# Normalising attention in the transposed 32x32 blocks and packing head groups in pairs before the output projection

### Which function is being tuned?

```
x = x + attn(layernorm(x));  x = x + ffn(layernorm(x))
attn: q,k,v = h@Wq.T, h@Wk.T, h@Wv.T; q,k rotated by cos/sin; 16 heads of 16
  memory = sum_s (elu(k)+1) v ;  norm = sum_s (elu(k)+1)
  mem_out = (elu(q)+1) @ memory / ((elu(q)+1) . norm)
  attn    = softmax(q k^T / 4) @ v
  combined = sigmoid(gate) * mem_out + (1-sigmoid(gate)) * attn
  return combined @ Wo.T
ffn:  fwht(silu(x@W1.T) * (x@W3.T)) @ W2.T        # hidden size 1024
```

### What does the change do?

The arithmetic stays in the transposed blocks. `den_cols` and `rden` become `lin_t` and `att_t`, both [128 positions in blocks, 4 groups, 8 blocks, 32 columns], where each block's 32 columns are one strip: 16 outputs, the denominator, 15 of no use. There the factor is one number per partition and block, so it is applied with a broadcast over 16 columns, and only those 16 columns are multiplied and added. The second transpose of the factors is gone. The sum is written so that two groups lie side by side in one block (columns 0 to 15 and 16 to 31), and one block transpose of 256 columns brings a pair back into `att`. Its strips are now full: 16 outputs of the even group and 16 of the odd one.

`project_out` runs once for each pair instead of once for each group, at h=1 and h=4. `wo` is [128, 2, 256], laid out on the host (`by_strip`), loaded with one transfer, and the clearing by POOL is gone. Pair 0 waits for the transpose after u=0; pair 1 for the one after u=2. ACT's copy of the next `lin` waits for an earlier point than before. Semaphores are renamed accordingly (`pack_s` is new, `rden_s` and `wo_zero` are gone).

```diff
-        den_cols = narrow_raw[:, 0:NG * S]
-        rden = narrow_raw[:, NG * S:]
+        lin_t = narrow_raw[:, 0:NG * S].rearrange("p (g k n) -> p g k n", g=NG, n=STRIP)
+        att_t = narrow_raw[:, NG * S:].rearrange("p (g k n) -> p g k n", g=NG, n=STRIP)
-        wo = sb("wo", [P, NG, D])
+        wo = sb("wo", [P, NG // 2, D])
...
-                sp.wait_ge(wo_zero, 1)
-                for j in range(4):
-                    sp.dma_start(wo[STRIP * j:STRIP * j + HD, :, :],
-                                 woT.rearrange("(g j e) n -> j e g n", j=4, e=HD)[j]).then_inc(wo_in, 16)
+                sp.dma_start(wo[:].rearrange("p q n -> p (q n)"), woT).then_inc(wo_in, 16)
...
-                    act.wait_ge(comb_s, NP * b)
+                    act.wait_ge(dencol_s, (NP + 1) * (b - 1) + 1)
...
-            pool.memset(wo[:], 0.0).then_inc(wo_zero, 1)
...
             def norm_linear(b):
-                pool.wait_ge(rden_s, (NP + 1) * b + 1)
-                v = lin.rearrange("p g n -> p (g n)")
-                pool.tensor_tensor(v, v, rden, ALU.mult).then_inc(norm_lin, 1)
+                pool.wait_ge(ginv_s, (NP + 1) * b + 1)
+                v = lin_t[:, :, :, 0:HD].rearrange("p g k n -> p (g k) n")
+                w = ginv_lin[:].rearrange("p g k -> p (g k)").unsqueeze(2).broadcast_to([P, NG * S // STRIP, HD])
+                pool.tensor_tensor(v, v, w, ALU.mult).then_inc(norm_lin, 1)
...
-                dve.transpose(den_cols[:, cols], src.rearrange("p g n -> p (g n)")).then_inc(dencol_s, 1)
+                dve.transpose(turned[:, groups].rearrange("p g k n -> p (g k n)"),
+                              src[:, groups].rearrange("p g n -> p (g n)")).then_inc(dencol_s, 1)
...
-                full = [P, width[1] * width[2], STRIP]
-                dve.transpose(rden[:, cols].rearrange("p (k n) -> p k n", n=STRIP),
-                              ginv[:, groups].rearrange("p g k -> p (g k)").unsqueeze(2).broadcast_to(full)).then_inc(rden_s, 1)
...
-                piece = att[:, gs, :].rearrange("p g n -> p (g n)")
-                dve.tensor_tensor(piece, piece, rden[:, gs.start * S:gs.stop * S], ALU.mult).then_inc(norm_att, 1)
+                count = gs.stop - gs.start
+                pair = gs.start // 2
+                piece = att_t[:, gs, :, 0:HD]
+                scale = ginv[:, gs].unsqueeze(3).broadcast_to([P, count, S // STRIP, HD])
+                dve.tensor_tensor(piece, piece, scale, ALU.mult).then_inc(norm_att, 1)
                 dve.wait_ge(norm_att, NP * b + u + 1)
                 dve.wait_ge(norm_lin, b + 1)
-                dve.tensor_tensor(piece, piece, lin[:, gs, :].rearrange("p g n -> p (g n)"), ALU.add).then_inc(comb_s, 1)
+                packed = att_t[:, 2 * pair].rearrange("p k (g n) -> p g k n", n=HD)
+                dve.tensor_tensor(packed[:, gs.start % 2:gs.start % 2 + count], piece, lin_t[:, gs, :, 0:HD], ALU.add).then_inc(pack_s, 1)
+                if u != 1:
+                    dve.wait_ge(pack_s, NP * b + u + 1)
+                    dve.transpose(att[:, 2 * pair, :], att_t[:, 2 * pair].rearrange("p k n -> p (k n)")).then_inc(comb_s, 1)
...
-            def project_out(b, g):
+            def project_out(b, pair):
-                pe.wait_ge(comb_s, NP * b + (1, 1, 2, 3)[g])
+                pe.wait_ge(comb_s, 2 * b + pair + 1)
                 bank = pv_bank
                 for tt in range(TT):
-                    mm = pe.matmul(bank[:, tt, :], att[:, g, tt * P:tt * P + P], wo[:, g, :],
+                    mm = pe.matmul(bank[:, tt, :], att[:, 2 * pair, tt * P:tt * P + P], wo[:, pair, :],
...
-                    if 1 <= h < 5 and has(r - 1):
-                        project_out(r - 1, h - 1)
+                    if h in (1, 4) and has(r - 1):
+                        project_out(r - 1, h // 4)
...
+    def by_strip(w):
+        return np.ascontiguousarray(np.asarray(w).T.reshape(2, 2, 4, HD, D).transpose(2, 1, 3, 0, 4).reshape(P, 2 * D))
```

More of the change, by code:

```diff
@@ L164, in build @@
         ginv = sb("ginv", [P, NG, S // STRIP])
+        ginv_lin = sb("ginv_lin", [P, NG, S // STRIP])
         gcol = sb("gcol", [P, NG])
@@ L186, in build @@
         (score_ps, rowmax_s, maxT_ps, nm_hi_s, nm_lo_s, maxrow_in, exp_ps, prob_s, pv_group, att_sb, dencol_s,
-         inv_s, ginv_s, rden_s, norm_att, norm_lin, comb_s, wo_ps, x2_s) = [sem(n) for n in (
+         inv_s, ginv_s, norm_att, norm_lin, pack_s, comb_s, wo_ps, x2_s) = [sem(n) for n in (
              "score_ps rowmax_s maxT_ps nm_hi_s nm_lo_s maxrow_in exp_ps prob_s pv_group att_sb dencol_s "
-             "inv_s ginv_s rden_s norm_att norm_lin comb_s wo_ps x2_s").split()]
+             "inv_s ginv_s norm_att norm_lin pack_s comb_s wo_ps x2_s").split()]
         (up_ps, tanh_s, gated_s, hid_s, hid_hi_s, hid_lo_s, down_ps, y_s, y_out) = [sem(n) for n in (
@@ L708, in weights @@
                 groups = slice(0, NG) if use == 0 else PIECES[use - 1]
-                cols = slice(groups.start * S, groups.stop * S)
-                blocks = den_cols[:, cols].rearrange("p (k n) -> p k n", n=STRIP)
                 if use == 0:
                     dve.wait_ge(lin_sb, 2 * (b + 1))
-                    src = lin
+                    src, turned, weight = lin, lin_t, ginv_lin
                     if b == 0:
                         dve.wait_ge(gate_s, 3)
-                    else:
-                        dve.wait_ge(ginv_s, n)
-                        dve.wait_ge(norm_att, NP * b)
+                        dve.wait_ge(wqkv_hi_s, 3)
+                        dve.wait_ge(wqkv_lo_s, 3)
+                    else:
+                        dve.wait_ge(norm_lin, b)
+                        dve.wait_ge(pack_s, NP * b)
                 else:
                     dve.wait_ge(att_sb, NP * b + use)
-                    src = att[:, groups, :]
-                    dve.wait_ge(inv_s, n)
-                dve.transpose(den_cols[:, cols], src.rearrange("p g n -> p (g n)")).then_inc(dencol_s, 1)
+                    src, turned, weight = att, att_t, ginv
+                    dve.wait_ge(comb_s, 2 * b)
+                dve.transpose(turned[:, groups].rearrange("p g k n -> p (g k n)"),
+                              src[:, groups].rearrange("p g n -> p (g n)")).then_inc(dencol_s, 1)
                 dve.wait_ge(dencol_s, n + 1)
@@ L726, in weights @@
                     dve.wait_ge(ginv_s, n)
-                dve.reciprocal(inv[:, groups].rearrange("p g k -> p (g k)"), blocks[:, :, HD]).then_inc(inv_s, 1)
+                dve.reciprocal(inv[:, groups], turned[:, groups, :, HD]).then_inc(inv_s, 1)
                 dve.wait_ge(inv_s, n + 1)
-                if n >= 1:
-                    dve.wait_ge(rden_s, n)
                 gw = gate2[:, 1 if use == 0 else 0, groups]
                 width = [P, groups.stop - groups.start, S // STRIP]
-                dve.tensor_tensor(ginv[:, groups], inv[:, groups], gw.unsqueeze(2).broadcast_to(width), ALU.mult).then_inc(ginv_s, 1)
@@ L734, in weights @@
-                dve.wait_ge(ginv_s, n + 1)
-                if use > 0:
-                    dve.wait_ge(norm_lin, b + 1)
-                full = [P, width[1] * width[2], STRIP]
-                dve.transpose(rden[:, cols].rearrange("p (k n) -> p k n", n=STRIP),
-                              ginv[:, groups].rearrange("p g k -> p (g k)").unsqueeze(2).broadcast_to(full)).then_inc(rden_s, 1)
+                dve.tensor_tensor(weight[:, groups], inv[:, groups], gw.unsqueeze(2).broadcast_to(width), ALU.mult).then_inc(ginv_s, 1)
@@ L1003, in residual_in @@
                     pe.matmul(bank[:, tt, :], ident, xs[:, b, tt, :], start=(tt == 0), stop=False, skip_group_check=True)
-            def project_out(b, g):
-                if g == 0 and b == 0:
-                    pe.wait_ge(wo_in, 64)
-                pe.wait_ge(comb_s, NP * b + (1, 1, 2, 3)[g])
+            def project_out(b, pair):
+                if pair == 0 and b == 0:
+                    pe.wait_ge(wo_in, 16)
+                pe.wait_ge(comb_s, 2 * b + pair + 1)
                 bank = pv_bank
                 for tt in range(TT):
-                    mm = pe.matmul(bank[:, tt, :], att[:, g, tt * P:tt * P + P], wo[:, g, :],
-                                   start=False, stop=(g == NG - 1), skip_group_check=True)
-                if g == NG - 1:
+                    mm = pe.matmul(bank[:, tt, :], att[:, 2 * pair, tt * P:tt * P + P], wo[:, pair, :],
+                                   start=False, stop=(pair == 1), skip_group_check=True)
+                if pair == 1:
                     mm.then_inc(wo_ps, 1)
@@ L1178 @@
         "x": np.ascontiguousarray(L0_attn_hidden_states),
-        "wqT": by_dim(L0_attn_Wq), "wkT": by_dim(L0_attn_Wk), "wvT": turned(L0_attn_Wv), "woT": turned(L0_attn_Wo),
+        "wqT": by_dim(L0_attn_Wq), "wkT": by_dim(L0_attn_Wk), "wvT": turned(L0_attn_Wv), "woT": by_strip(L0_attn_Wo),
         "gate": gates,
```

6 lines of the change are left out of this document (3 added, 3 removed).

### Where does the old version spend its time?

One profiled execution on the slowest core, in us unless ns is written; L12 is line 12 of the kernel. 1 busy time (PEld: TensorE's weight loads), 2 busy tenths in 40 slices (PEclk: granted clock), 3 DMA queues, 4 the chain that ended last, 5 costly groups with the idle time before them and its releaser, 6 DMA issues.

```text
span 232.1 us, 4131 instructions
## 1 busy us (share of the span) xinstructions
PE 198.8 (86%) x1492; PEld 173.0 (75%) x1492; DVE 160.3 (69%) x337; ACT 96.9 (42%) x196; POOL 92.2 (40%) x81
## 2 busy tenths in 40 slices
PE   0585899869997599999998999999689999859894
PEld 0474789745595599977977989778589977649892
DVE  6766786485679977198899774679988364954432
ACT  3373112258730335687003346870124668022331
POOL 8612998744053572336013932520112133012232
PEclk9999999997999799999997999999999999999999
DMA  6977800000450000032400000325000100000101
GB/s 198 385 265 170 232 8 0 0 6 18 127 138 0 0 0 8 3 87 80 113 0 3 0 7 3 90 82 154 0 3 6 45 3 1 0 4 0 47 3 45
DMA packets 12817, 13.55 MB, mean 58 GB/s; under 512 B 1436, under 2 KB 12156, under 8 KB 12796
## 3 DMA queue, kind: packets, MB, share of 16 engines
q1 hardware_dynamic: 11468, 12.10, 17.5%
q10 hardware_dynamic: 1328, 1.19, 2.0%
HBM read 5.71 MB, written 1.05 MB: 29 GB/s over the span
## 4 chain that ended last, share of the span: by engine, by line
PE 49%; issue 24%; DVE 11%; POOL 8%; ACT 3%; DMA 1%; ACTq 1%; POOLq 1%; DVEq 0%
PE score_bank L925 6%; PE exp_bank L943 5%; POOL hid_lo L550 4%; PE exp_bank L1034 4%; PE score_bank L1034 4%; PE down_bank L1056 3%; DVE rowmax_pad L657 3%; PE pv_bank L960 3%; PE pv_bank L1073 3%; PE down_bank L1073 3%; PE misc_bank L993 2%; POOL wide_raw L556 2%; PE exp_bank L1038 2%; PE score_bank L1038 2%; PE down_bank L1060 2%
## 5 line engine op out<-in xcount | busy, mean ns | idle before, releaser
L657 DVE TENSOR_REDUCE rowmax_pad<-score_bank 128x2 f32<-128x512 f32 x64 | 43.1, 686 | 11.6 <-PE score_bank L925 11.5
L550 POOL TENSOR_TENSOR hid_lo<-wide_raw,hid_hi 128x256 fp32r<-128x256 f32 x32 | 23.8, 745 | 66.6 <-ACT hid_hi L409 66.6
L376 ACT ACTIVATE prob<-exp_bank 128x512 f32<-128x512 f32 x64 | 36.8, 601 | 15.5 <-PE exp_bank L943 15.1
L925 PE MATMUL score_bank<-k_stack,q_stack 128*128 128x256 f32 x128 | 32.2, 341 | 9.5 <-DVE rowmax_pad L657 8.1
L925 PEld LDWEIGHTS score_bank<-k_stack,q_stack 128*128 128x128 f32 x128 | 22.1, 200 | 13.0 <-DVE rowmax_pad L657 7.6
L943 PE MATMUL exp_bank<-q_stack,k_stack 128*128 128x256 f32 x128 | 26.2, 305 | 2.4 <-DMA q_stack<-nmT_lo 1.3
L943 PEld LDWEIGHTS exp_bank<-q_stack,k_stack 128*128 128x128 f32 x128 | 18.9, 193 | 9.8 <-ACT prob L376 5.4
L765 DVE SCALAR_TENSOR_TENSOR wide_raw<-wide_raw,score_bank 128x256 f32<-128x256 f32 x16 | 6.7, 419 | 22.3 <-ACT wide_raw L403 22.3
L1012 PE MATMUL pv_bank<-wo,att 128*128 128x256 f32 x64 | 16.7, 385 | 2.7 <-DVE att L750 2.7
L1056 PE MATMUL down_bank<-w_hi,hid_hi 128*128 128x256 f32 x64 | 17.5, 296 | 1.4 <-ACT hid_hi L409 1.4
L388 ACT ACTIVATE xs<-pv_bank 128x512 f32<-128x512 f32 x4 | 2.4, 597 | 36.0 <-DVE stats L621 36.0
(11 more groups left out here) (130 smaller groups left out, 519.2 us busy)
## 6 DMA issues: line engine op xcount, KB each, us to landing
q_stack<-part_hi SPq DMA_DIRECT2D x16, 128.0 KB
k_stack<-part_hi SPq DMA_DIRECT2D x14, 128.0 KB
xs<-in_x SPq DMA_DIRECT2D x4, 256.0 KB, 3.3
wide_raw<-in_w1T SPq DMA_DIRECT2D x1, 1024.0 KB, 8.4
wide_raw<-in_w3T SPq DMA_DIRECT2D x1, 1024.0 KB, 10.5
prob<-in_w2T SPq DMA_DIRECT2D x1, 1024.0 KB, 12.8
q_stack<-part_lo SPq DMA_DIRECT2D x8, 128.0 KB
out_y<-xs SPq DMA_DIRECT2D x8, 128.0 KB, 1.8
```

Source lines behind the costliest of these rows:

```text
L376: act.activation(prob[:, h % 8], exp_bank[h % 2][:], ACT.Exp, scale=SCALE).then_inc(prob_s, 1)
L550: pool.tensor_tensor(hid_lo[:, n % 3, :], ffn_work[n % 3], hid_hi[:, n % 3, :].bitcast(F32), ALU.subtract).then_inc(hid_lo_s, 1)
L657: dve.tensor_reduce(rowmax[:, h, :], score_bank[h % 2][:], AX.X, ALU.max).then_inc(rowmax_s, 1)
L925: mm = pe.matmul(bank[:, tt, :], q_stack[:, h, tt * P:tt * P + P], k_stack[:, h, :], start=True, stop=True)
```

### What were the times without the change?

| | |
|---|---|
| median of three runs | 236.3 us |
| lowest, highest | 234.07, 237.19 us |
| the profiled execution | 234.01 us |
| its span in the trace | 232.1 us |
| PE, PEld busy | 198.8 us (86%), 173.0 us (75%) |
| DVE busy | 160.3 us (69%) |
| ACT, POOL busy | 96.9 us (42%), 92.2 us (40%) |
| mean granted PE clock | 0.978 of full |

### What happened to the run time?

The kernel now needs 1.0% less time.

| | before | changed |
|---|---|---|
| median of 20 runs each, alternating | 235.71 us | 232.94 us |
| lowest, highest | 232.58, 237.19 | 229.96, 235.15 |
| ratio, 95% interval | | 0.9897, 0.986 to 0.9935 |
| profiled execution, its span | 234.01, 232.1 us | 233.38, 231.3 us |
| PE, DVE, POOL busy | 198.8, 160.3, 92.2 us | 193.3, 146.0, 86.2 us |

The changed kernel is 1% faster, which is inside the 2% that the prediction named. The ratios in this document leave out every execution more than 1.5% above the fastest of its kernel, so they can differ from the quotient of the medians beside them. PE lost 5.5 us of busy time, DVE 14.3 and POOL 6.0, and the kernel 2.4 to 2.8 us.

A forecast was written before the change was run, and what follows sets the result against it. DVE's chain was taken to bound the round starts, PE's back-to-back work the rest. Terms -2.4 - 0.8 - 0.3 - 0.3 + 0.7 = -3.1 us, from the median 236.3 to 233.2 us; range 229.0 to 236.6.

The forecast's parts named there:

- the 2% that the prediction named: Whole kernel: smallest difference from no change a measurement can tell, 4.7 us; a result within it got chance 0.75.
- the clock's term: Round 3: one more PE stretch at 1.2 GHz after less PE work, +0.7 us, bounds 0 to 1.6.
- PE's half costs nothing and gives nothing: Output projection, rounds 1 to 4: 8 us of PE work removed, almost none on the path, edit costed at nothing.
- DVE's combine: Combine pieces in round 4: u=0 falls to 2.4 us, u=1 to 1.45, u=2 to 1.85; 8.2 us become 5.7.
- the third rival: DVE's product and sum: strided halves cost like full blocks, so only -1.3 us, 235.0; chance 0.14.
- POOL's overlap: Round 4, u=0: the sum may meet POOL's operation and wait, losing 0.5 us of the 2.4 us gain.
- Where DVE's gain is lost: Rounds 1 to 3: DVE waits for PE's scores, so only -0.3, -0.3 and -0.8 us count; round 4 counts fully, -2.4.
- the second rival: Rounds 1 to 4: four more half-clock stretches cost 6.4 us against 3.8 saved, +2.6, 238.9 us; chance 0.09.

The follow-up runs named there:

- filled kernels: Both kernels with useless matrix products of 128x256 added where PE waits: 232.77 us for the kernel before, 229.08 us for the changed one.
- filled kernel before: Kernel before with 88 useless matrix products added at the places where PE waits in rounds 0 to 4: 232.77 us, ratio 0.9926.
- filled changed kernel: Changed kernel with 118 useless matrix products added where PE waits in rounds 0 to 4: 229.08 us, ratio 0.9787 to the kernel before.
- fillers in round 4 alone: Changed kernel with useless matrix products in round 4 only, 7 before pair 1 and 10 before the transposes: 231.16 us, ratio 0.9864.
- fillers in rounds 0 to 3 alone: Changed kernel with useless matrix products where PE waits in rounds 0 to 3, none in round 4: 230.10 us, ratio 0.978.
- the first run: Kernel before with the output projection of head groups 1 and 2 left out, DVE's work unchanged: 235.71 us against 236.13, ratio 0.9999.
- the second run: Changed kernel with four more projection products in each round, so PE has its old work and DVE the new combine: 233.53 us, ratio 0.9882.
- the last two of the first four runs: Kernel before without the normalising product L747: for the last batch only, 233.69 us (0.9902); for batches 0 to 2, u=0 and u=1, 235.65 us (0.9992).
- the first four experiments: Kernel before without half the projection (0.9999); changed kernel with old PE work (0.9882); kernel before without L747 in the last batch (0.9902) or the others (0.9992).

### Why was the prediction right?

The median was put at 233.2 us and came at 232.94; the mechanism was right for DVE and PE, and the clock's term was misplaced and too small. That the number came so close has luck in it: the forecast was 3.1 us below a median of 236.3, and 2.8 us below one of 235.71 was measured. The filled kernels allow the sum to be read term by term, because in them the clock hardly interferes. The first row below is DVE's last step of the row maxima in round 0, the others are the layer norm statistics of rounds 1 to 4 and the last sum. In the filled kernel before:

```profile
47.37 0.28 DVE L756 SCALAR_TENSOR_TENSOR nmT_lo<-pv_bank,nmT_hi 32x128 fp32r<-32x128 f32 x1 [1.55 <-ACT nmT_hi L365]
74.41 0.75 DVE L621 BATCH_NORM_STATS2 stats<-pv_bank 128x6 f32<-128x256 f32 x2
119.83 0.75 DVE L621 BATCH_NORM_STATS2 stats<-pv_bank 128x6 f32<-128x256 f32 x2
163.87 0.76 DVE L621 BATCH_NORM_STATS2 stats<-pv_bank 128x6 f32<-128x256 f32 x2
203.84 0.76 DVE L621 BATCH_NORM_STATS2 stats<-pv_bank 128x6 f32<-128x256 f32 x2 [1.22 <-PE pv_bank L1020]
228.26 0.75 DVE L774 TENSOR_TENSOR xs<-xs,down_bank 128x256 f32<-128x256 f32 x2 [1.85 <-PE down_bank L1068]
```

And in the filled changed kernel:

```profile
46.30 0.28 DVE L754 SCALAR_TENSOR_TENSOR nmT_lo<-pv_bank,nmT_hi 32x128 fp32r<-32x128 f32 x1 [1.55 <-ACT nmT_hi L363]
72.99 0.75 DVE L619 BATCH_NORM_STATS2 stats<-pv_bank 128x6 f32<-128x256 f32 x2
118.11 0.75 DVE L619 BATCH_NORM_STATS2 stats<-pv_bank 128x6 f32<-128x256 f32 x2
161.36 0.76 DVE L619 BATCH_NORM_STATS2 stats<-pv_bank 128x6 f32<-128x256 f32 x2
199.04 0.76 DVE L619 BATCH_NORM_STATS2 stats<-pv_bank 128x6 f32<-128x256 f32 x2 [1.22 <-PE pv_bank L1018]
223.49 0.75 DVE L772 TENSOR_TENSOR xs<-xs,down_bank 128x256 f32<-128x256 f32 x2 [1.87 <-PE down_bank L1066]
```

| stretch | filled before, us | filled changed, us | difference | predicted |
|---|---|---|---|---|
| to the statistics of round 1 | 27.04 | 26.69 | -0.35 | -0.3 |
| round 1 to round 2 | 45.42 | 45.12 | -0.30 | -0.3 |
| round 2 to round 3 | 44.04 | 43.25 | -0.79 | -0.8 |
| round 3 to round 4 | 39.97 | 37.68 | -2.29 | -2.4 |
| round 4 to the last sum | 24.42 | 24.45 | +0.03 | 0 |

Together -3.70 us, predicted -3.8. These are two single executions, so agreement to 0.1 us in each row is more than they can promise. (The 1.07 us in the first rows, ahead of any combine, isn't the change: over all the profiles this moment lies from 46.50 to 47.37 in the variants of the kernel before and from 46.15 to 47.49 in those of the changed one.)

The same instructions in the unfilled kernel before (204.70 is in the earlier trace rows) and the unfilled changed kernel:

```profile
46.50 0.28 DVE L756 SCALAR_TENSOR_TENSOR nmT_lo<-pv_bank,nmT_hi 32x128 fp32r<-32x128 f32 x1 [1.55 <-ACT nmT_hi L365]
74.53 0.76 DVE L621 BATCH_NORM_STATS2 stats<-pv_bank 128x6 f32<-128x256 f32 x2
120.66 0.75 DVE L621 BATCH_NORM_STATS2 stats<-pv_bank 128x6 f32<-128x256 f32 x2
164.72 0.76 DVE L621 BATCH_NORM_STATS2 stats<-pv_bank 128x6 f32<-128x256 f32 x2
229.06 0.75 DVE L774 TENSOR_TENSOR xs<-xs,down_bank 128x256 f32<-128x256 f32 x2 [1.85 <-PE down_bank L1060]
```

```profile
47.49 0.28 DVE L754 SCALAR_TENSOR_TENSOR nmT_lo<-pv_bank,nmT_hi 32x128 fp32r<-32x128 f32 x1 [1.55 <-ACT nmT_hi L363]
75.52 0.74 DVE L619 BATCH_NORM_STATS2 stats<-pv_bank 128x6 f32<-128x256 f32 x2
121.43 0.75 DVE L619 BATCH_NORM_STATS2 stats<-pv_bank 128x6 f32<-128x256 f32 x2
164.70 0.76 DVE L619 BATCH_NORM_STATS2 stats<-pv_bank 128x6 f32<-128x256 f32 x2
227.91 0.75 DVE L772 TENSOR_TENSOR xs<-xs,down_bank 128x256 f32<-128x256 f32 x2 [1.86 <-PE down_bank L1058]
```

What half clock costs is the unfilled time less the filled one:

| stretch | before: unfilled, filled | cost | changed: unfilled, filled | cost |
|---|---|---|---|---|
| to the statistics of round 1 | 28.03, 27.04 | 0.99 | 28.03, 26.69 | 1.34 |
| round 1 to round 2 | 46.13, 45.42 | 0.71 | 45.91, 45.12 | 0.79 |
| round 2 to round 3 | 44.06, 44.04 | 0.02 | 43.27, 43.25 | 0.02 |
| round 3 to round 4 | 39.98, 39.97 | 0.01 | 37.63, 37.68 | -0.05 |
| round 4 to the last sum | 24.36, 24.42 | -0.06 | 25.58, 24.45 | 1.13 |

Together 1.67 us before and 3.23 after; costs under 0.1 us are noise. It is the clock that makes the difference, and not the fillers by themselves: two executions that stayed at full clock without fillers in the stretch were as short as the filled ones, 26.76 us to the statistics of round 1 (fillers in round 4 alone) and 24.41 from round 4 to the last sum (198.78 to 223.19, fillers in rounds 0 to 3 alone).

- **PE's half costs nothing and gives nothing:** right, by the first run. Its cover in round 4 is thinner than I wrote: the second run's profile shows 0.7 us of it exposed with the new combine.
- **DVE's combine:** right. 2.53, 1.41 and 1.93 to 2.01 us against the predicted 2.4, 1.45 and 1.85. The product and the sum of 128 elements take 292 ns, like the row of 136, and not the 425 of the third rival. The Trainium skill, VectorE: DVE Perf Modes, section "The TRN2 errata", gives (N + 151) / 0.96 ns for an fp32 tensor_tensor, by which they are estimated at 291 and 424 ns; the trace agrees, 292 and 425, for strided and broadcast operands too.
- **POOL's overlap:** the 1.17 us product became 0.43 us, because it ended before POOL's operation began. The sum did meet it, as the prediction feared, but came first: it ran from 196.86 to 197.29 in its usual 0.43 us, and POOL's operation, from 197.02, took 0.86 us instead of 0.73. So the 0.5 us weren't lost. In round 1 `ginv` still waits for POOL's long operation, 1.07 us, as it did.
- **Where DVE's gain is lost:** right, by the last two of the first four runs and by the waits for scores.
- **The clock:** the step that failed. I expected one more stretch at half clock in round 3, because 1.7 us of PE work would leave the stretch from 163.0 to 170.2. It didn't: that stretch holds 4.76 us of work after and 4.77 before, since the removed products stood ahead of it, among the scores of 159.5 to 161.7. The rows gave little ground for a fall either: round 2's fall came behind 3.26 busy us of 4.8, and round 3 stayed at full clock with 4.77 of 7.2, much the same share. And where such a fall in round 3 did come, in the profile with half the PE work alone, it cost next to nothing. The changed kernel's profile has no fall there and none in round 2, but one after round 4's waits, and that stretch cost 1.1 us (25.58 us against 24.45). The kernel before can have it too: the run that shortened only batches 0 to 2 leaves round 4 as it was, and its profile is at half clock from 209.0 to 212.3 and takes 25.78 us from the statistics of round 4 to the last sum. So that the change brings this stretch isn't shown.
- **The clock's size:** too small. In these profiles the changed kernel loses 1.6 us more to the clock than the kernel before, where the sum had 0.7. By the medians the unfilled kernels differ by 2.8 and, in the other rounds, 2.0 us and the filled ones by 3.7, which gives 0.9 to 1.7; by the ratios, 2.4 and 1.1 us against 3.3, it is 0.9 to 2.2. The bounds in the sum were 0 to 1.6.

That last point also carries the second rival. Work without use raised the mean granted clock of the changed kernel from 0.939 to 0.976 up to 0.988 to 0.998. The Trainium skill, TensorE: Matmul & The Clock Gate, section "What's actually happening", says that activity releases a throttled default; the trace agrees. The rival's mechanism is real, its price here is about 1 to 2 us and not 6.4. Part of the reason is that a stretch at half clock can be free: from the statistics of round 2 to those of round 3 the profile before takes 44.06 us with a stretch from 123.2 to 126.2 in it, and the filled kernel before 44.04 without.

### What carries over to other kernels?

Price an edit at the place where its engine is waited for: 8 us of PE work were worth nothing alone, and the change with its 14 us of DVE work 3.7 with the waits filled, nearly two thirds of it in the one stretch where no scores stood beside the combine. Such a stretch, the first or last item of a software pipeline, is the place to shorten first. Before taking a wait of the matrix engine for harmless, look at the granted clock behind it, and try cheap products in the wait: in the changed kernel they were worth 4.3 us, more than the change itself.

### What did the runs show of the hardware that I had not expected?

- Products whose result nobody reads, about 0.12 us each from start to start, made both kernels faster: 2.5 us of 235.3 before, 4.3 of 233.3 after.
- The times of the kernel before come in groups that go with the clock. Of its 29 runs beside the first four experiments, those with a mean granted clock of 0.978 took 233.7 to 233.8 us, and those with 0.969 took 235.2 to 236.4, except one of 233.6. A stretch at half clock counts 0.5 in the mean, so (1 - clock) x 2 x span gives an estimated 10.2 and 14.5 us at half clock. So much of the spread of this kernel goes with which stretches fell to half clock. It isn't all: the filled kernel before took 231.6 to 234.3 us at 0.989 to 0.998, and the changed kernel 230.0 to 233.4 at 0.975 to 0.977, which no run explains.
- What a stretch at half clock costs depends on where it falls: 1.0 to 1.3 us in round 0, 0.7 to 0.8 in round 1, next to nothing in rounds 2 and 3, and 1.1 in round 4.
- A tensor_tensor of 8 elements lasts 0.17 us alone and 1.07 us when it meets a long POOL operation in round 1, in the changed kernel, and 1.08 in the kernel before.
